# Causal masks of the attention weights: a select on GpSimd in place of mask products on TensorE

**Profiler page.** One profiled execution on the slowest core, in us unless ns is written; L12 is line 12 of the kernel. 1 busy time (PEld: TensorE's weight loads), 2 busy tenths in 40 slices (PEclk: granted clock), 3 DMA queues, 4 the chain that ended last, 5 costly groups with the idle time before them and its releaser, 6 DMA issues. The chain is left out here.

```text
span 8930.5 us, 142900 instructions
## 1 busy us (share of the span) xinstructions
PE 6966.4 (78%) x41712; PEld 2559.3 (29%) x41712; DVE 7250.7 (81%) x7030; ACT 5106.7 (57%) x7567; POOL 3682.5 (41%) x1881
## 2 busy tenths in 40 slices
PE   7977777777777777777554788888888888888777
PEld 2322222222222222222222222222222222222344
DVE  2139999999999999999555888888878787878688
ACT  2335555555555555555443477767676776777522
POOL 0028888888888888888200000000000000000166
PEclk9989999999999999999777799999999999999999
DMA  3234444444444444444555101010101001010022
GB/s 102 90 129 168 166 168 166 164 163 167 167 168 166 168 165 168 165 160 165 177 188 179 36 8 29 8 30 7 31 7 30 18 19 28 10 28 10 30 66 67
DMA packets 349826, 888.26 MB, mean 99 GB/s; under 512 B 42810, under 2 KB 131770, under 8 KB 346570
## 3 DMA queue, kind: packets, MB, share of 16 engines
q1 hardware_dynamic: 349404, 882.54, 29.5%
HBM read 730.44 MB, written 151.95 MB: 99 GB/s over the span
## 5 line engine op out<-in xcount | busy, mean ns | idle before, releaser
L1558 DVE TENSOR_REDUCE at_top<-at_ring 128x2 f32<-128x1024 f32 (+2 forms) x2384 | 2597.6, 1124 | 603.7 <-PE at_ring L1381 327.5
L1508 ACT ACTIVATE at_weights<-at_ring,d 128x1024 f32<-128x1024 f32 (+3 forms) x2304 | 2348.4, 1042 | 809.6 <-PE at_ring L1394 571.1
L733 POOL TENSOR_TENSOR ss_drive<-ss_b_sb,ss_dx 128x1024 f32<-128x1024 f32 x1028 | 2410.8, 2357 | 402.5 <-DVE ss_h L827 356.5
L827 DVE TENSOR_TENSOR_SCAN ss_h<-ss_ps_decay,ss_carry,ss_drive 128x1024 f32<-128x1024 f32 x1025 | 2403.9, 2345 | 64.8 <-POOL ss_drive L733 60.0
L654 ACT ACTIVATE ss_ps_decay<-ss_delta,d 128x512 f32 (+1 forms) x2053 | 1399.4, 682 | 1377.4 <-DVE ss_h L827 1377.4
L539 PE MATMUL ss_ps_y<-ss_hc,c 128*128 128x512 f32 x4104 | 1988.2, 604 | 138.2 <-POOL ss_bc L782 138.2
L1551 POOL TENSOR_TENSOR at_o_out<-at_o_sb,at_inverse 128x512 f32<-128x512 f32 x64 | 81.2, 1269 | 4015.4 <-DVE at_inverse L1582 4015.4
L1443 PE MATMUL at_ps_o<-at_weights,at_v_sb 128*32 128x256 f32 (+2 forms) x16896 | 1420.1, 409 | 9.5 <-ACT at_weights L1508 9.4
L836 DVE TENSOR_TENSOR ss_hc<-ss_h,ss_ps_c 128x1024 f32<-128x1024 f32 x1025 | 1252.3, 1222 | 85.3 <-PE ss_ps_c L529 47.7
L529 PE MATMUL ss_ps_c<-ss_bc,c 96*128 (+1 forms) x2052 | 634.6, 391 | 784.1 <-DVE ss_hc L836 763.2
L1381 PE MATMUL at_ring<-at_k_sb,at_q_sb 48*128 48x512 f16 (+3 forms) x4768 | 930.5, 388 | 377.7 <-ACT at_weights L1508 257.8
(11 more groups left out here) (197 smaller groups left out, 6321.6 us busy)
## 6 DMA issues: line engine op xcount, KB each, us to landing
ss_b_sb<-b_rows SPq DMA_DIRECT2D x1032, 512.0 KB, 3.7
cb_y<-scan_out SPq DMA_DIRECT2D x20, 2048.0 KB, 10.6
ss_x_in<-scan_in SPq DMA_DIRECT2D x66, 512.0 KB, 5.5
scan_in<-cf_dir SPq DMA_DIRECT2D x16, 2048.0 KB, 6.9
scan_out<-ss_y_sb SPq DMA_DIRECT2D x64, 512.0 KB, 5.5
ex_att<-attended SPq DMA_DIRECT2D x68, 256.0 KB, 2.8
values<-cb_v_sb SPq DMA_DIRECT2D x64, 256.0 KB, 2.2
at_v_sb<-values SPq DMA_DIRECT2D x8, 2048.0 KB, 18.5
```

Of the source, the lines that this page charges most:

```text
L733: nc.gpsimd.tensor_tensor(drive[:, n % RING, :], b_sb[:, n % RING, :], dx[:, ds(half(q), STEP)], ALU.mult).then_inc(driven, 1)
L827: nc.vector.tensor_tensor_scan(h[:, n % 2, :], decay_of(n), drive[:, n % RING, :], initial=carry[:, ds(((q % SCAN_CHUNKS + SCAN_CHUNKS - 1 ...
L1508: nc.scalar.activation(weights[:, x % 2, p, :, off:BANK], ring[place][:, :].rearrange("p (e q) -> p e q", q=BANK)[:, :, off:BANK], ACT.Exp ...
L1558: nc.vector.reduce_max(top[:, :, p, t, kk], ring[slot][:, :].rearrange("p (e q) -> p e q", q=BANK)[:, :, 0:width], AX.X).then_inc(maxed, 1)
```

**Starting point.**

| what | value |
|---|---|
| time, median of 3 | 8928.3 us |
| profiled execution: time, span | 8932.47 us, 8930.5 us |
| attention (4900 to 8420 us): TensorE, VectorE, ScalarE, GpSimd busy | 2984.07, 2838.21, 2404.38, 81.44 us of 3520 |
| granted TensorE clock in that stretch | 0.93 of full speed |

**Reference program.**

```python
def _L1_attn_ref(x, w_attn, w_proj):
    ...
    att = jnp.einsum('bqhd,bkhd->bhqk', q, k) * scale
    causal = jnp.tril(jnp.ones((Tt, Tt), dtype=bool))
    att = jnp.where(causal[None, None, :, :], att, -jnp.inf)
    att = jax.nn.softmax(att, axis=-1)
    out = jnp.einsum('bhqk,bkhd->bqhd', att, v).reshape(Bt, Tt, Ct)
    return out @ w_proj
```

**Change tried.** The four mask products that follow the scores of a diagonal step are left out. GpSimd instead sets the weights above the diagonal to zero in `weights`, in place, one instruction for each diagonal step and pair of heads, after the exponential; the weighted sum of a diagonal step waits for both. The output product of a block stays on GpSimd, in program order behind the selects of its own block and ahead of those of the next. The mask products of the maxima stay. Elsewhere a semaphore of another stage is merged with one that it had beside it.

```diff
-            sp.wait_ge(ones_done, 1)
+            sp.wait_ge(ready, 4)
             sp.dma_start(k_ones, ones[:, :]).then_inc(ones_stored, 16)
...
+        def mask_of(u, i, y):
+            return (block_of(u, i) * BLOCK_TILES + (y - i * BLOCK_TILES)) * 2
...
             def scores(slot, r, x, p):
...
-                                            start=True, stop=not diag)
-                if diag:
-                    last = masks([out[:, 0:P] for out in outs], above)
+                                            start=True, stop=True)
                 last.then_inc(scored, 1)
...
                 if piece == 0:
                     pe.wait_ge(weighed, step(u, x) * 2 + 2)
+                    if y >= i * BLOCK_TILES:
+                        pe.wait_ge(masked, mask_of(u, i, y) + 2)
...
-            with pool.Fori(0, UNITS * QBLOCKS) as n:
-                pool.wait_ge(inverted, n * BLOCK_TILES + BLOCK_TILES)
-                pool.wait_ge(o_stored, n * 16)
-                nc.gpsimd.tensor_tensor(o_out[:, :], o_sb[:, :], inverse[:, :], ALU.mult).then_inc(scaled, 1)
+            with pool.Fori(0, UNITS) as u:
+                for i in range(QBLOCKS):
+                    n = block_of(u, i)
+                    for t in range(BLOCK_TILES):
+                        x = STEPS[i] + i * BLOCK_TILES + t
+                        for p in range(PAIRS):
+                            weighed_due = worked_out(pool, step(u, x) * 2 + (p + 1))
+                            pool.wait_ge(ones_loaded, ONES_COUNT)
+                            pool.wait_ge(weighed, weighed_due)
+                            tile = weights[:, x % 2, p, :, t * P:(t + 1) * P]
+                            nc.gpsimd.affine_select(out=tile, in_=tile, pattern=[[0, SIDES], [1, P]], base=0, channel_multiplier=-1,
+                                                    compare_op=ALU.is_ge, fill=0.0).then_inc(masked, 1)
+                    pool.wait_ge(inverted, n * BLOCK_TILES + BLOCK_TILES)
+                    pool.wait_ge(o_stored, n * 16)
+                    nc.gpsimd.tensor_tensor(o_out[:, :], o_sb[:, :], inverse[:, :], ALU.mult).then_inc(scaled, 1)
```

More of the change, by code:

```diff
@@ L885, in conv_back @@
                  "gated xr_done xr_silu out_done out_silu tok_done t_added stats_done moments_done t_log_done t_rstd_done "
-                 "xn_done xn_turned xn_copied q_done k_done v_done hi_done lo_done v_copied t_stored ones_done ones_stored").split()
+                 "xn_done xn_turned xn_copied q_done k_done v_done hi_done lo_done v_copied t_stored ones_stored").split()
         (y_loaded, x_loaded, ready, added, mean_done, centred, squared, var_done, log_done, rstd_done, norm_done, scale_done,
          gated, xr_done, xr_silu, out_done, out_silu, tok_done, t_added, stats_done, moments_done, t_log_done, t_rstd_done,
-         xn_done, xn_turned, xn_copied, q_done, k_done, v_done, hi_done, lo_done, v_copied, t_stored, ones_done, ones_stored) = map(sem, names)
+         xn_done, xn_turned, xn_copied, q_done, k_done, v_done, hi_done, lo_done, v_copied, t_stored, ones_stored) = map(sem, names)
         gate_loaded, left_loaded, v_stored, qk_stored = ([sem(f"{n}{i}") for i in range(2)] for n in ("gate_loaded", "left_loaded", "v_stored", "qk_stored"))
@@ L955, in _ @@
             nc.gpsimd.memset(eps[:, :], LN_EPS_SCAN).then_inc(ready, 1)
-            nc.gpsimd.memset(ones[:, :], ONES).then_inc(ones_done, 1)
+            nc.gpsimd.memset(ones[:, :], ONES).then_inc(ready, 1)
         @block.tensor
@@ L1239, in attention @@
         names = ("ones_loaded k_loaded q_loaded v_loaded scored weighed summed max_scored maxed negated turned "
-                 "m_hi_done m_rest_done m_mid_done m_lo_done m_stored m_loaded o_copied sums_done inverted scaled o_stored").split()
+                 "m_hi_done m_rest_done m_mid_done m_lo_done m_stored m_loaded o_copied masked sums_done inverted scaled o_stored").split()
         (ones_loaded, k_loaded, q_loaded, v_loaded, scored, weighed, summed, max_scored, maxed, negated, turned,
-         m_hi_done, m_rest_done, m_mid_done, m_lo_done, m_stored, m_loaded, o_copied, sums_done, inverted, scaled, o_stored) = map(sem, names)
+         m_hi_done, m_rest_done, m_mid_done, m_lo_done, m_stored, m_loaded, o_copied, masked, sums_done, inverted, scaled, o_stored) = map(sem, names)
         block = ctx.enter_context(nc.Block())
@@ L1389, in scores @@
                 i, y = PLACES[x]
-                diag, off = y >= i * BLOCK_TILES, off_of(x)
+                off = off_of(x)
                 outs = [ring[slot][:, e * BANK + off:(e + 1) * BANK] for e in range(SIDES)]
```

**Estimate beforehand.** VectorE's reduction was taken as the largest load in steady attention steps, with TensorE close behind. The terms -35 + 32 + 44 gave about 41 us slower, 8970 us, in a range of 8890 to 9050.

**After the run.** The edit cost 1.1% of the run time.

The changed kernel takes 9020.5 us (median of 4 runs, 9010.01 to 9034.23) against 8927.7 us for the kernel before (4 runs): a ratio of 1.0108, 95% interval 1.009 to 1.0125. It is 93 us slower.

The account below looks back on a forecast made before the run.

Parts of the forecast that it names:

- The queue: GpSimd, a unit's first two blocks: selects wait behind the previous block's output product; 44 us lost over eight units.
- The gain on TensorE: Diagonal steps: removing mask products frees 144 us of TensorE; a quarter, 35 us, comes back where TensorE binds.
- The select in the chain: Between a step's second exponential and weighted sum: a new link exceeds 0.42 us of slack; 32 us lost over 64 blocks.
- The 0.65 us: Estimated time of one 128x256 select on GpSimd, from half of the 1270 ns that a 128x512 product takes.
- The strongest way to the other side: Diagonal steps: a 0.3 us select fits the slack, half of TensorE's 144 us returns; about 8880 us; faster 0.27.

**Why the prediction was half right.**

Forecast was 8970 us, 41 us slower, in a range of 8890 to 9050; measured were 9020 us, 93 us slower. The direction and the range hold, the size is less than half of the measured one. The main cause of the slowdown is GpSimd's program order: the selects of a unit's first two blocks (a unit is an image and four heads, a block 512 queries) stand behind the output product of the block before, which waits for four reciprocals of VectorE. In the second block of every unit TensorE stood still for 5.20 us over it, and with the product moved behind those selects, and nothing else changed, the kernel took 8970.5 us instead of 9020.5. The forecast had this queue; what it had wrong is the gain that it set against it.

- *The queue, forecast 44 us* (1.5 us at a unit's start, 4 us in its second block, eight units). Right in mechanism and place, a little small: moving the product brought back 50 us. With the mask products on TensorE kept as well it was worth 61: the kernel stood 79 us over the kernel before that ran beside it, and 18 us with the product moved (9008.5 against 8929.3 us, 8956.0 against 8938.0). In one second block VectorE stood idle for 4.19 us, near the 4 forecast. What was missed is that TensorE's granted clock falls during the standstill, so that the steps behind it run at half speed for some us more.
- *The gain on TensorE, forecast as a quarter of the 144 us that the mask products take, 35 us.* This is the step that failed, and it makes up 45 of the 52 us between forecast and measurement. With the mask products left out and no selects at all, the kernel took 8939.7 us against 8929.3: no gain, and if anything 10 us of loss (interval 0 to 0.19%). The six later blocks of the units won 25 us in the trace, but the first two, where the steps are short and TensorE often waits, lost 23: the granted clock there fell from 0.91 to 0.76. With the products kept in these two blocks alone, the clock there was 0.90, the loss gone, and the kernel took 8920.0 us against 8938.0. The prediction priced the products by the time that they take, and not by the clock that they hold up. Even where the clock isn't lost the gain was 18 us, half of the forecast; the quarter rested on no row.
- *The select in the chain, forecast 32 us, as 0.5 us in each of 64 blocks.* The sum came out by luck: the place and the parts were wrong. The step from no masking (8939.7 us) to selects without the queue (8970.5 us) is 31 us, but the select takes 0.406 us and not the 0.65 estimated. With the mask products kept and the queue gone it was 18 us, and in the trace all blocks but the units' last lost nothing. The last blocks lost 22 us, 14 of them in their last steps, where no maxima are left and every select is a link of the chain (waits of 0.71, 1.15 and 0.77 us in one unit).
- *The 0.65 us* came from halving a product with two inputs (1270 ns for 128x512, so 635). The select has one input and took 406 ns for 128x256: 1.6 ns for each of 256 columns, against 2.5 for each of 512. The Trainium skill, GPSIMD Engine Reference, section Engine selection, says that on GpSimd an elementwise instruction with two inputs is about twice as slow as on VectorE while one with one input runs roughly at line rate; these two durations agree with a lower price per element for one input.
- *The strongest way to the other side*, a select that fits in the slack: with the mask products kept it did fit in all blocks but the last, but the half of TensorE's 144 us that was to come back with it did not.

From the medians the steps are +10 us for the products left out, +31 for selects in the chain and +50 for the queue, 91 of the 93 us measured. With the products left out last, each kernel set against the kernel before that ran beside it, they are +18 for the selects, +61 for the queue and +14 for the products. The queue is the largest either way.

What stays open: where the selects' cost lies when the mask products are gone. The medians give 31 us and the two traces 44, of which 22 in the units' last blocks and 25 in the third to the seventh, while with the products kept the latter show none. With the last blocks alone given back to the mask products their last steps took as long as before the change, 14 us less, and yet the whole time did not move (8968.0 us against 8970.5).

**What to carry to other kernels.**

Before work is given to an engine that looks idle, read what its queue already holds: an instruction in program order that waits for a late input delays everything put behind it, and here that cost 50 us while the engine was idle for most of the time. Small matmuls beside the critical path may be what keeps TensorE at its full clock; price their removal by the stretches in which TensorE waits most, not by their busy time. A step with slack can take a new link for nothing, as all blocks but a unit's last did here with the mask products kept, and the same link costs time at a stage's end, where the work that filled the slack has run out (14 us over eight units).

**What the runs showed of the hardware.**

The granted clock of TensorE reacted to the loss of matmuls that took 0.28 us for four: in blocks 0 and 1 it went from 0.91 to 0.76 without them, to 0.90 with them back in those blocks alone, and to 0.92 with them and the selects. The same eight products of a weighted sum took 0.64 us at 2.4 GHz and 1.08 us at 1.2 GHz, and the pair that spreads the row sums 1.12 and 2.07 us. The Trainium skill, TensorE: Matmul & The Clock Gate, section What's actually happening, says that the array's clock is set to half or full by how busy TensorE has been of late; the two durations of each, after stretches with and without idle time, agree with it.
